# Four probability tiles of a batch's last block, and three of each block in the first batch, multiplied whole in plain fp32

**Profile.** One profiled execution on the slowest core, in us unless ns is written; L12 is line 12 of the kernel. 1 busy time (PEld: TensorE's weight loads), 2 busy tenths in 40 slices (PEclk: granted clock), 3 DMA queues, 4 the chain that ended last, 5 costly groups with the idle time before them and its releaser, 6 DMA issues.

```text
span 3736.6 us, 52788 instructions
## 1 busy us (share of the span) xinstructions
PE 3457.0 (93%) x15816; PEld 2642.2 (71%) x15816; DVE 3130.6 (84%) x5296; ACT 2768.3 (74%) x5121; POOL 2854.8 (76%) x2244
## 2 busy tenths in 40 slices
PE   6999999999999989999999999999999999999963
PEld 5777667777777777777777777777767777777742
DVE  7999689986899879997899968999689987999742
ACT  5888778887787867777777777788777786777720
POOL 2999768895788948888588876888578894888800
PEclk9999999999999999999999999999999999999976
DMA  4000110003122241223322232222422223122266
GB/s 128 6 12 8 54 57 21 21 18 102 54 71 71 68 126 56 62 64 92 105 71 71 70 99 82 66 62 70 131 64 71 71 68 103 50 62 69 82 225 227
DMA packets 263885, 281.30 MB, mean 75 GB/s; under 512 B 144048, under 2 KB 144560, under 8 KB 263600
## 3 DMA queue, kind: packets, MB, share of 16 engines
q1 hardware_dynamic: 263600, 277.92, 24.6%
HBM read 168.82 MB, written 100.66 MB: 72 GB/s over the span
## 4 chain that ended last, share of the span: by engine, by line
PE 68%; DVE 10%; issue 8%; POOL 7%; DMA 3%; ACT 2%; SPq 1%; POOLq 0%; DVEq 0%; ACTq 0%
PE sum_bank L1033 10%; PE max_bank L854 10%; PE score_bank L920 10%; PE sum_bank L1029 9%; PE score_bank L922 9%; POOL probs_low L448 7%; DVE total_bank L736 4%; PE score_bank L886 4%; DVE tile_max L684 3%; PE side_bank L977 3%; PE side_bank L886 2%; DMA resid<-in_x 1%; PE side_bank L874 1%; PE side_bank L933 1%; PE side_bank L935 1%
## 5 line engine op out<-in xcount | busy, mean ns | idle before, releaser
L448 POOL TENSOR_TENSOR probs_low<-probs,probs_high 128x512 fp32r<-128x512 f32 x2048 | 2613.2, 1303 | 346.0 <-PE sum_bank L1033 259.2
L546 ACT ACTIVATE probs<-score_bank 128x512 f32<-128x512 f32 x2048 | 1235.0, 603 | 462.6 <-PE score_bank L922 396.0
L684 DVE TENSOR_REDUCE tile_max<-max_bank 128x1 f32<-128x512 f32 x1920 | 1302.8, 683 | 213.8 <-PE max_bank L854 209.0
L736 DVE TENSOR_TENSOR total_bank<-total_bank,probs 128x512 f32<-128x512 f32 x1856 | 1280.2, 690 | 59.0 <-ACT probs L546 44.7
L549 ACT ACTIVATE probs_high<-score_bank 128x512 fp32r<-128x512 f32 x2048 | 1233.0, 602 | 0.0
L1033 PE MATMUL sum_bank<-probs_low,values 128*128 128x512 f32 x2048 | 852.3, 416 | 39.6 <-POOL probs_low L448 35.2
L920 PE MATMUL score_bank<-queries,keys_high 128*128 128x512 f32 x2048 | 830.3, 405 | 13.7 <-ACT probs_high L549 6.7
L1029 PE MATMUL sum_bank<-probs_high,values 128*128 128x512 f32 x2048 | 819.6, 400 | 1.8 <-ACT sums_t L521 1.8
L922 PE MATMUL score_bank<-queries_shift,keys_low 128*128 128x512 f32 x2048 | 811.7, 396 | 0.0
L854 PE MATMUL max_bank<-keys_high,search_q 128*128 128x512 f32 x1792 | 748.8, 418 | 58.3 <-DVE tile_max L684 56.3
L1033 PEld LDWEIGHTS sum_bank<-probs_low,values 128*128 128x128 f32 x2048 | 384.8, 188 | 250.8 <-POOL probs_low L448 186.4
(11 more groups left out here) (153 smaller groups left out, 3239.0 us busy)
## 6 DMA issues: line engine op xcount, KB each, us to landing
x_in<-in_x SPq DMA_DIRECT2D x64, 1024.0 KB, 5.5
resid<-in_x SPq DMA_DIRECT2D x56, 1024.0 KB, 5.5
out<-resid SPq DMA_DIRECT2D x56, 1024.0 KB, 5.1
lat_scratch<-parts SPq DMA_DIRECT2D x128, 128.0 KB, 2.6
side_split<-lat_scratch SPq DMA_DIRECT2D x120, 128.0 KB, 3.0
mix_scratch<-parts SPq DMA_DIRECT2D x120, 128.0 KB, 2.7
side_split<-mix_scratch SPq DMA_DIRECT2D x96, 128.0 KB, 3.0
search_q<-queries SPq DMA_DIRECT2D x64, 128.0 KB, 4.4
```

What stands on the lines that cost most here:

```text
L448: nc.gpsimd.tensor_tensor(probs_low[:, t % NL, :], probs[:, t % NE, :], raw(probs_high[:, t % NE, :]), ALU.subtract).then_inc(probs_low_re ...
L546: nc.scalar.activation(probs[:, t % NE, :], score_bank[t % 2][:, :], ACT.Exp).then_inc(probs_ready, 1)
L684: nc.vector.reduce_max(out, searched[:, :], AX.X).then_inc(max_taken, 1)
L736: nc.vector.tensor_tensor(total[:, :] if t == KEYTILES - 1 else total_bank[:, :], total_bank[:, :], probs[:, t % NE, :], ALU.add).then_inc ...
```

**Timings so far.**

| What | Value |
|---|---|
| median of 3 runs | 3740.91 us (3740.4 to 3741.57) |
| the profiled execution | 3738.35 us, its span 3736.6 us, granted TensorE clock 0.977 |
| busy over the span | PE 93%, VectorE 84%, GpSimd 76%, ScalarE 74% |
| busy in 170 to 210 us, first batch | PE 38.86, VectorE 37.72, ScalarE 33.20, GpSimd 38.34 of 40.00 us |
| the chain that ended last | PE 68%, VectorE 10%, issue 8%, GpSimd 7%, ScalarE 2% |

**Computes.**

```python
def _L0_conv_ref(feature_map, concepts, w_theta, w_phi, w_g, w_o, gamma_sa, gamma_moca):
    def conv1x1(x, w):
        return jnp.einsum('bchw,oc->bohw', x, w / np.sqrt(w.shape[1]))
    def casual_attention(q, k, v):
        score = jax.nn.softmax(jnp.einsum('bcn,bcm->bnm', q, k), axis=-1)
        return jnp.einsum('bnm,bcm->bnc', score, v)
    B, C, H, W = feature_map.shape          # 8, 512, 64, 64
    L, HW = 64, H * W                       # 4096 pixels, 256 concepts
    th = conv1x1(feature_map, w_theta).reshape(B, L, HW)
    ph = conv1x1(feature_map, w_phi).reshape(B, L, HW)
    g = conv1x1(feature_map, w_g).reshape(B, L, HW)
    lat = casual_attention(th, ph, g).reshape(B, L, H, W)
    sa_out = gamma_sa * conv1x1(lat, w_o) + feature_map
    enc = conv1x1(sa_out, w_theta).reshape(B, L, HW)
    phi_c = jnp.broadcast_to(concepts.T[None], (B, L, 256))
    lat2 = casual_attention(enc, phi_c, phi_c).reshape(B, L, H, W)
    return gamma_moca * conv1x1(lat2, w_o) + sa_out
```

**Modification.** In 53 of the 2,048 key tiles ("whole" tiles) ScalarE makes only the fp32 exponential, GpSimd makes no low part, and TensorE makes one matmul of the values, read as fp32, with the fp32 probabilities. These are tiles 5, 12, 19 and 26 of the last block of each of the 8 batches, and tiles 7, 11 and 20 of blocks 0 to 6 of the first batch. The low buffers and the counts of the split tiles go by a running number of split tiles.

```diff
 
 
+def whole(n):
+
+    kb, t = n // KEYTILES, n % KEYTILES
+    if kb % BLOCKS == BLOCKS - 1:
+        return t in WHOLE_LAST
+    return kb < BLOCKS and t in WHOLE_FIRST
+
+
+
+WHOLE_LAST, WHOLE_FIRST = (5, 12, 19, 26), (7, 11, 20)
+SPLITS = list(itertools.accumulate((not whole(n) for n in range(BATCH * BLOCKS * KEYTILES)), initial=0))
+SPLIT_TILES = [n for n in range(BATCH * BLOCKS * KEYTILES) if not whole(n)]
 SETUP_STEPS = 6
 
 FIRST = 1
@@ -442,10 +455,13 @@
             def split_probs(b, j, t):
 
                 n = (b * BLOCKS + j) * KEYTILES + t
-                pool.wait_ge(probs_high_ready, n + 1)
-                if not (isinstance(n, int) and n < NL):
-                    pool.wait_ge(probs_used, n - NL + 1)
-                nc.gpsimd.tensor_tensor(probs_low[:, t % NL, :], probs[:, t % NE, :],
+                if whole(n):
+                    return
+                i = SPLITS[n]
+                pool.wait_ge(probs_high_ready, i + 1)
+                if i >= NL:
+                    pool.wait_ge(probs_used, SPLIT_TILES[i - NL] + 1)
+                nc.gpsimd.tensor_tensor(probs_low[:, i % NL, :], probs[:, t % NE, :],
                                         raw(probs_high[:, t % NE, :]), ALU.subtract).then_inc(probs_low_ready, 1)
 
             def lat_low_step(b, j):
@@ -541,9 +557,14 @@
                 act.wait_ge(scores_ready, n + 1)
                 if started:
 
-                    act.wait_ge(probs_low_ready, n - NE + 1)
+                    if whole(n - NE):
+                        act.wait_ge(probs_used, n - NE + 1)
+                    else:
+                        act.wait_ge(probs_low_ready, SPLITS[n - NE + 1])
                     act.wait_ge(probs_added, n - NE + 1)
                 nc.scalar.activation(probs[:, t % NE, :], score_bank[t % 2][:, :], ACT.Exp).then_inc(probs_ready, 1)
+                if whole(n):
+                    return
                 if started:
                     act.wait_ge(probs_used, n - NE + 1)
                 nc.scalar.activation(probs_high[:, t % NE, :], score_bank[t % 2][:, :], ACT.Exp)\
@@ -915,6 +936,13 @@
                 if not first:
                     first_search(b, j - 1, 3)
 
+            def exp_done(n):
+
+                if whole(n):
+                    pe.wait_ge(probs_ready, n + 1)
+                else:
+                    pe.wait_ge(probs_high_ready, SPLITS[n + 1])
+
             def score(b, j, t):
 
                 mm(score_bank[t % 2][:, :], keys_high[:, t * PART:(t + 1) * PART], queries_flat[:, q_cols(b, j)],
@@ -1004,7 +1032,7 @@
                     pe.wait_ge(values_ready, (b + 1) * BLOCKS + FIRST)
                     for t in range(LEAD):
                         if t >= 2:
-                            pe.wait_ge(probs_high_ready, kb * KEYTILES + t - 1)
+                            exp_done(kb * KEYTILES + t - 2)
                         score(b, 0, t)
                 for t in range(KEYTILES):
                     n = kb * KEYTILES + t
@@ -1016,7 +1044,7 @@
                     if ahead < KEYTILES or not last:
                         if ahead == KEYTILES:
                             pe.wait_ge(shift_taken, kb + 2)
-                        pe.wait_ge(probs_high_ready, n + LEAD - 1)
+                        exp_done(n + LEAD - 2)
                         if ahead < KEYTILES:
                             score(b, j, ahead)
                         else:
@@ -1025,13 +1053,18 @@
                         shift_row(kb + 1)
                     if t == 0:
                         pe.wait_ge(sums_copied, kb + FIRST)
-                    pe.wait_ge(probs_high_ready, n + 1)
-                    mm(sum_bank[:, :], values[:, t, :], probs_high[:, t % NE, :], start=t == 0, stop=False)
+                    exp_done(n)
+                    if whole(n):
+                        mm(sum_bank[:, :], raw(values[:, t, :]), probs[:, t % NE, :],
+                           start=False, stop=False).then_inc(probs_used, 1)
+                    else:
+                        mm(sum_bank[:, :], values[:, t, :], probs_high[:, t % NE, :], start=t == 0, stop=False)
                     for to, i in beside[1:]:
                         search(b, to, i)
-                    pe.wait_ge(probs_low_ready, n + 1)
-                    mm(sum_bank[:, :], values[:, t, :], probs_low[:, t % NL, :],
-                       start=False, stop=t == KEYTILES - 1).then_inc(probs_used, 1)
+                    if not whole(n):
+                        pe.wait_ge(probs_low_ready, SPLITS[n + 1])
+                        mm(sum_bank[:, :], values[:, t, :], probs_low[:, SPLITS[n] % NL, :],
+                           start=False, stop=t == KEYTILES - 1).then_inc(probs_used, 1)
                     if t in PE_TURN and not first:
                         if side >= 2 and PE_TURN[t] == 0:
                             pe.wait_ge(resid_added, KTILES * (kb - 2 * BLOCKS) + FIRST)

```

More of the change, by code:

```diff
@@ L1 @@
+import itertools
 import math
```

**Estimate beforehand.** GpSimd was taken to set the pace in last blocks, with ScalarE close behind, and to be just ahead of TensorE in the first batch's other blocks. Gains of 17, 4 and 2 us, 23 off 3740.9, gave 3718 us, range 3703 to 3733.

**Outcome.** The kernel needs nearly the same time, 0.18% less.

The kernel takes 3733.97 us (median of 20 runs, 3726.64 to 3740.37) against 3741.69 us before (20 runs, 3733.47 to 3745.97). The ratio is 0.9982 with a 95% interval of 0.9975 to 0.9989: 6.7 us less, with 4 to 9 us in the interval. The forecast was 3718 us, 23 us less, and 3733.97 us lies just outside its range.

The account below looks back on a forecast made before the run.

Parts of the forecast that it names:

- TensorE's waits for GpSimd have room for the plain product: Last blocks, batches 1 to 7: 6.5 us of waits absorb 1.9 us added; ScalarE's relief caps gain at 2.4 us each.
- The first batch's last block gives about 4 us: Last block of the first batch: it has no side work and gains about 4 us.
- The first batch's other blocks give 0.3 us each: Three whole tiles a block take 3.9 us off GpSimd, add 1.4 us to TensorE; 2 us gained in all.
- The plain product takes about 0.95 us: TensorE, each whole tile: one plain fp32 product, estimated at 4 x 0.24 us, replaces two matmuls, 0.47 us more.
- The way to the other side: All 53 whole tiles: TensorE's added cost isn't paid back, 25 us more, 3766 us; slower by over 0.2%: chance 0.06.

Follow-up runs that it names:

- the second trace: The unaltered change traced and timed once more against the kernel before: 3735.56 us against 3742.11 us, ratio 0.998 (0.9971 to 0.9989).
- the cheap product: The change with its 53 whole tiles multiplied once as fp32r, low part left out, against the kernel before: 3716.66 us, ratio 0.9932 (0.992 to 0.9945).

**Why the prediction was right on the direction and wrong on the size.**

The change made the kernel 6.7 us faster (4 to 9 us), and 23 us was forecast. The main cause of the measured gain is one block, the last of the first batch: from its first exponential to the copy of its sums it went from 48.3 to 43.0 us, 5.4 us less by the unrounded starts. Some 3.3 us of that come from whole tiles in the blocks ahead of it, which shifted the timing so that VectorE's first addition no longer stood still for 6.3 us; with whole tiles in blocks 0 to 6 alone the last block took 45.1 us. The other 2.1 us are its own four whole tiles.

- **TensorE's waits for GpSimd have room for the plain product, and so the seven later last blocks give 2.4 us each, 17 us in all.** This step failed and is nearly the whole of the miss. These blocks cost 1.4 us in all: 324.2 us before, 325.6 us after. The forecast had read 6.5 us of waits from 815 to 858 us, which is only in part the last block of batch 1 (830.33 to 876.46 us), and took them as time into which any added work of TensorE would fit. The waits before, in batch 4's last block (2165 to 2212 us):

```profile
PEld sum_bank L1033 <- POOL probs_low L448: 8.8, 18, 1.2
...
PE sum_bank L1033 <- POOL probs_low L448: 1.6, 3, 0.7
...
POOL probs_low L448 <- PE sum_bank L1033: 0.5, 1, 0.5
```

  The loads waited 8.8 us, the matmuls 1.6 us. Neither is the room itself: a load waits beside the matmul ahead of it, and a matmul's recorded 0.4 us hides a part of a wait, as matmuls that lack nothing start 0.23 us apart. By these starts (the distances from a tile's first to its second product, less 0.23 us, added up) the second products came about 4.2 us late in the block. So TensorE had room, but not where the whole tiles stand. With the plain product replaced by one fp32r product of 0.23 us, the low part left out, the same block took 44.07 instead of 46.57 us: 0.63 us less for each of the four tiles, just what TensorE no longer did. That shows that the price of the plain product was paid in full. Four whole tiles put 4 x 0.40 = 1.6 us on TensorE, the relief of the other two engines gave back about 1.4 us (the difference to the 0.24 us that the block lost), and most of the 5.2 us that GpSimd was spared became its waits for TensorE. In the same block they went from 0.5 to 5.0 us, and with the one fp32r product they were 2.2 us (the change, then the one product):

```profile
POOL probs_low L464 <- PE sum_bank L1066: 5.0, 6, 1.4
...
POOL probs_low L464 <- PE sum_bank L1070: 2.2, 4, 0.8
```

- **The first batch's last block gives about 4 us.** The measured 5.4 us is near by luck, as most of it has another reason. The block's own four tiles gave 2.1 us once the long addition was gone, and with these four tiles alone, the addition still there, the block took 48.1 us against 48.3.
- **The first batch's other blocks give 0.3 us each, 2 us in all.** Right in kind, and smaller still: 301.2 us went to 300.7 us (300.3 in the second trace). Of the 3.9 us a block that GpSimd was spared nearly nothing arrived. The forecast put GpSimd just ahead of the others; in block 3 TensorE, VectorE and GpSimd were busy 41.8, 40.6 and 41.2 of 42.9 us, so none was alone at the limit. Which of them holds these blocks is argued from the busy times and not shown: with the cheap product these seven blocks took 296.8 us, 3.9 us less, though TensorE did 13 us less.
- **The plain product takes about 0.95 us, 0.47 us more than the two.** It took 0.86 us, 0.40 us more. The term was slightly too dear and not what failed: at 0.47 us the 28 tiles would have cost 2 us more, an estimate from 28 x 0.07 us.
- **The way to the other side**, that nothing of the relief comes back, would have cost 53 x 0.47 = 25 us. Its mechanism, GpSimd's relief turning into waits on TensorE, is what happened in the last blocks of batches 1 to 7; but 1.4 of 1.6 us a block came back, so it was nearly a wash there.

The profile's page of before has no row for the 6.3 us addition, and the forecast didn't have it at all.

**What to carry to other kernels.**

Before work is moved from one engine to another, look whether the receiving engine is idle at the very places that get dearer, and not only somewhere in the stretch. TensorE had about 4 us of gaps in a block here, and yet each us that the whole tiles put on it was paid, because the engine that was relieved then waited for it. Compare blocks one by one across traces, and measure a block to its last product and not to its last exponential, since 0.4 of 0.6 us lost came back after it. When one block of many gains more than the moved work, look for an instruction whose duration jumps; the timing that removed it may be had directly, here by an addition with one operand in PSUM, which alone took about 4.5 us (1 to 8) off the kernel before.

**What the runs showed of the hardware.**

- A VectorE addition with both operands in SBUF waits for GpSimd's subtraction on SBUF. Where GpSimd is idle, as at the start of block 1 in batch 2, it takes 0.69 us. In after it began at 390.70 us, while GpSimd was at work; it was done at 392.02 us, 0.55 us behind the end of that subtraction, and the next subtraction took 1.73 instead of 1.29 us. GpSimd's timeline of after:

```profile
390.18 1.29 POOL L464 TENSOR_TENSOR probs_low<-probs,probs_high 128x512 fp32r<-128x512 f32 x1
...
391.43 1.73 POOL L464 TENSOR_TENSOR probs_low<-probs,probs_high 128x512 fp32r<-128x512 f32 x1
```

  The Trainium skill, "SBUF — State Buffer", section "Who interferes with whom", says that such an instruction contends with a GpSimd instruction that reads SBUF, and that one with at most one SBUF input, outside the modes that use two ports, doesn't. The trace agrees: with a copy and an addition of one SBUF operand each, the two took 0.69 and 0.70 us at the same place.
- The wait can span several GpSimd instructions. Before, the addition began at 391.27 us, beside a running subtraction. Four more subtractions passed it, and it ended at 397.54 us, 0.55 us behind the last of them, this one:

```profile
395.67 1.32 POOL L448 TENSOR_TENSOR probs_low<-probs,probs_high 128x512 fp32r<-128x512 f32 x1
```

  ScalarE had meanwhile stopped for the addition, so GpSimd had no tile left, and only then VectorE got through. It happened in the three traces with nothing changed in blocks 0 to 6 and the addition whole (6.27, 6.29, 6.29 us), and in none of the four with whole tiles in these blocks. The stalled additions began 0.56 to 0.61 us after the start of GpSimd's running subtraction, those that got through with whole tiles ahead 0.52, 0.53, 0.52 and, with the one fp32r product, 0.85 us after it. So the place in the running subtraction alone doesn't decide; what does stays open.
- The idle time was followed by a lower clock. TensorE stood still for 2.04 us at 396.8 to 398.8 us, and its granted clock from 398 to 403 us was 0.66, a mix of its two levels of 1.2 and 2.4 GHz:

```profile
398.80 0.61 PE L920 MATMUL score_bank<-queries,keys_high 128*128 128x512 f32 x1 [2.04 <-ACT probs_high L549]
399.20 0.63 PE L922 MATMUL score_bank<-queries_shift,keys_low 128*128 128x512 f32 x1
399.63 0.63 PE L1029 MATMUL sum_bank<-probs_high,values 128*128 128x512 f32 x1
```

  The matmuls start 0.40 to 0.43 us apart there instead of 0.23. In the trace of the change the clock was 1.00 from 398 to 403 us. With the addition made in two it was 1.00 there too, but 0.57 from 433 to 437 us, at the block's end, after three waits of TensorE of 0.5 us. So the slower stretch came later in that trace and was not saved; whether the earlier gap has a part in where it falls is not shown.
